# Cross attention on eight cores: two of the first seven loads issued from ScalarE's queue

## What was changed

Pieces 1 and 3 are issued from ScalarE, as the first thing in its program. SP issues the other five, then all the rest as before. Sizes, semaphores and waits are the same.

```diff
+ACT_LOADS = (1, 3)
...
         def _(sp):
             for n, (c, first, last) in enumerate(xq_pieces):
-                sp.dma_start(xq_raw[:, c, first:last], xT_Wq[c, :, first:last]).then_inc(xq_loaded[n], 16)
+                if n not in ACT_LOADS:
+                    sp.dma_start(xq_raw[:, c, first:last], xT_Wq[c, :, first:last]).then_inc(xq_loaded[n], 16)
...
+            for n in ACT_LOADS:
+                c, first, last = xq_pieces[n]
+                act.dma_start(xq_raw[:, c, first:last], xT_Wq[c, :, first:last]).then_inc(xq_loaded[n], 16)
 
             for n, piece in enumerate(xq_act):
                 if piece is not None:
```

## What the kernel has to compute

```python
# x, ctx: (16, 256, 512) float32; D = 512
Q = einsum('bqd,de->bqe', x,   Wq) + bq
K = einsum('bkd,de->bke', ctx, Wk) + bk
V = einsum('bkd,de->bke', ctx, Wv) + bv
attn = softmax(einsum('bqe,bke->bqk', Q, K), axis=-1)     # no scaling
out  = einsum('bqk,bke->bqe', attn, V) + x
```

## Baseline

| what | value |
|---|---|
| time, median of 2 runs | 58.35 us (58.14 to 58.55) |
| profiled execution: time / span of its slowest core | 56.66 us / 54.8 us |
| TensorE busy (share of the span), core of the page | 49.7 us (91%) |
| VectorE busy / ScalarE busy | 27.3 us (50%) / 22.3 us (41%) |
| read from / written to HBM, one core | 6.56 MB / 1.05 MB |
| loads of `xT_Wq` on the chain of waits | 11% of the span |
| steps of SP's queue (line 120) on the chain of waits | 2% of the span |

### Profiler output for the unedited kernel

How to read it: one execution, slowest core, us unless ns; L and a number is a source line. 1 busy time by engine, 2 the same in 40 slices (tenths; PEclk the granted TensorE clock), 3 DMA queues, 4 the chain that set the end, 5 groups by cost and what they waited for, 6 DMA issues and landing times.

```text
span 54.7 us, 640 instructions; the slowest of 8 cores (54.4 to 54.8 us)
## 1 busy us (share of the span) xinstructions
PE 49.7 (91%) x243; PEld 40.6 (74%) x243; DVE 27.3 (50%) x40; ACT 22.3 (41%) x37; POOL 8.7 (16%) x12
## 2 busy tenths in 40 slices
PE   4999694999999999999999999999999999999800
PEld 3765272888888888888888899998788888888600
DVE  0010635459685899999755052333045090665820
ACT  4441007393757799935554034444070521200000
POOL 4000000000000000893699900000000000000000
PEclk9999999999999999999999999999999999999997
DMA  0589899999999998740000000000000000005591
GB/s 0 172 210 127 249 299 321 313 366 338 311 353 326 398 308 310 232 135 36 0 0 0 0 0 0 0 0 0 0 0 0 0 12 0 0 0 192 198 326 52
DMA packets 3154, 7.64 MB, mean 140 GB/s; under 512 B 464, under 2 KB 1232, under 8 KB 3152
## 3 DMA queue, kind: packets, MB, share of 16 engines
q1 hardware_dynamic: 3152, 7.61, 43.4%
HBM read 6.56 MB, written 1.05 MB: 139 GB/s over the span
## 4 chain that ended last, share of the span: by engine, by line
PE 78%; DMA 11%; SPq 2%; ACT 2%; DVE 1%; issue 1%
PE bank L279 22%; PE bank L281 22%; PE bank L280 22%; DMA xq_raw<-in_xT_Wq_dram 11%; PE bank L303 4%; PE bank L307 3%; PE bank L311 3%; SPq L120 2%; ACT xq_hi L158 2%; PE bank L364 2%; DVE out_rows L272 1%
## 5 line engine op out<-in xcount | busy, mean ns | idle before, releaser
L210 DVE TENSOR_TENSOR v_lo<-bank,v_hi 128x512 fp32r<-128x512 f32 x4 | 2.8, 692 | 8.6 <-ACT v_hi L158 8.6
L158 ACT CAST xq_hi<-xq_raw 128x256 fp32r<-128x256 f32 (+3 forms) x6 | 4.0, 690 | 6.5 <-DMA xq_raw<-in_xT_Wq_dram 6.5
L279 PE MATMUL bank<-wv_hi,ck_hi 128*128 128x512 f32 x16 | 6.5, 403 | 0.0
L210 DVE TENSOR_TENSOR xq_lo<-xq_raw,xq_hi 128x384 fp32r<-128x384 f32 (+2 forms) x8 | 4.9, 669 | 2.9 <-ACT xq_hi L158 2.9
L148 POOL TENSOR_TENSOR wv_lo<-wv_raw,wv_hi 128x512 fp32r<-128x512 f32 x2 | 3.0, 1516 | 20.7 <-ACT wv_hi L158 20.7
L281 PE MATMUL bank<-wv_hi,ck_lo 128*128 128x512 f32 x16 | 6.3, 392 | 0.0
L280 PE MATMUL bank<-wv_lo,ck_hi 128*128 128x512 f32 x16 | 6.2, 390 | 0.0
L279 PE MATMUL bank<-ck_hi 128*128 128x512 f32 x16 | 6.2, 389 | 0.0
L280 PE MATMUL bank<-ck_lo,ck_hi 128*128 128x512 f32 x16 | 6.2, 389 | 0.0
L281 PE MATMUL bank<-ck_hi,ck_lo 128*128 128x512 f32 x16 | 6.2, 389 | 0.0
L210 DVE TENSOR_TENSOR ck_lo<-ck_raw,ck_hi 128x1024 fp32r<-128x1024 f32 x4 | 4.9, 1226 | 1.6 <-ACT ck_hi L158 1.4
(11 more groups left out here) (49 smaller groups left out, 89.7 us busy)
## 6 DMA issues: line engine op xcount, KB each, us to landing
ck_raw<-in_cT_Wk_dram SPq DMA_DIRECT2D x4, 512.0 KB, 10.1
xq_raw<-in_xT_Wq_dram SPq DMA_DIRECT2D x2, 512.0 KB, 7.7
wv_raw<-in_Wv_dram SPq DMA_DIRECT2D x2, 512.0 KB, 12.9
x_rows<-in_x_dram SPq DMA_DIRECT2D x1, 1024.0 KB, 16.9
out_dram<-out_rows SPq DMA_DIRECT2D x3, 256.0 KB, 2.1
xq_raw<-in_xT_Wq_dram SPq DMA_DIRECT2D x3, 192.0 KB, 2.6
xq_raw<-in_xT_Wq_dram SPq DMA_DIRECT2D x1, 320.0 KB, 6.0
bv_rows<-in_bv_dram SPq DMA_DIRECT2D x1, 256.0 KB, 14.1
```

The source lines that it names most:

```text
L158: nc.scalar.copy(hi, raw).then_inc(done, 1)
L210: nc.vector.tensor_tensor(lo, raw, hi.bitcast(F32), ALU.subtract).then_inc(done, 1)
L279: nc.tensor.matmul(dst, a_hi, b_hi, start=first, stop=False, skip_group_check=begun_in_halves)
```

## Forecast, written ahead of the run

The prediction took the kernel, where the change acts, to be bound by the arrival of the first chunks. From 58.35 us it took 0.3 us for earlier issues and added 0.25 us for sharing: 58.3 us, range 57.4 to 59.5 us.

## On the chip

Slower: a run takes 2.2% more time than it did.

| what | before | after |
|---|---|---|
| time, median | 57.73 us (10 runs, 57.10 to 59.58) | 59.13 us (11 runs, 58.18 to 59.99) |
| ratio after / before | | 1.0216, 95% interval 1.0148 to 1.0285 |
| profiled execution: spans of the eight cores | 54.4 to 54.8 us | 53.5 to 54.1 us on four, 56.8 to 57.3 us on four |

The change made the kernel slower by 2.2% (the ratio leaves disturbed executions out, so it isn't quite the quotient of the medians). The forecast was 58.3 us and no change: the time of 59.13 us lies in the range of 57.4 to 59.5 us, but the kernel before took 57.73 us in these runs, so a slowdown came where no change was forecast.

What follows compares the result with a forecast made beforehand.

Steps and rivals of the forecast that it cites:

- The failed step: At the start, pieces 1 and 3 take turns with pieces 0 and 2; piece 3 ends as now; 0.25 us lost.
- the bound on the gain: At chunk 1's start, at most 1.73 us can be won; after 0.81 us chunk 2's bytes, coming no sooner, hold the work.
- both queues share the engines: At the first loads, the 16 DMA engines are already busy, so earlier issues mostly meet a full queue; 0.3 us back.
- The named way to the other side: On ScalarE, issues stand behind its 1.28 us table load, delaying chunk 1's start by about 1.2 us, to 59.5 us.
- The chance of 0.25 for slower: For the whole kernel, slower by over 2% had chance 0.25, beside 0.62 for within 2% and 0.13 for faster.

## Afterwards

### Why the prediction was wrong

In the following, piece 0 is the first load (the first weights and 256 tokens, 192 KB), piece 1 the second (192 KB), piece 3 the fourth (320 KB), with which the second of the four chunks of the first product, chunk 1, begins. The change issues pieces 1 and 3 from ScalarE's queue.

**The failed step: sharing was priced on the wrong load.** The prediction reasoned that the pieces of the two queues would take turns row by row, and asked only when piece 3 would end; it put 0.25 us on that. The taking of turns is there, and piece 3 even came earlier (8.04 in place of 8.31 us on the slowest core, 6.2 to 6.8 us on the four fast ones). What paid was piece 0, the first thing that TensorE needs. With two queues its last rows were late on one core of each pair: TensorE could start on it at 6.29 in place of 3.96 us. The prediction had no term for piece 0 at all.

**The main cause of the measured loss** is piece 3 on the second queue beside piece 0. With only piece 1 moved to ScalarE the kernel took 0.9991 of the time before (interval 0.9927 to 1.0054); with pieces 1 and 3 moved, on the same chip, 1.0163 (1.0099 to 1.0227); with only piece 3 moved, 1.034 (4 runs, no interval). With piece 4, the rest of chunk 1's weights, in the place of piece 3 it was 1.0058 (0.9987 to 1.0129). The latest core started on piece 0 at 4.06 us in the kernel before, at 4.80 with piece 1 alone, at 5.05 with pieces 1 and 4, at 6.29 with the change and at 7.50 us with piece 3 alone. So any load on the second queue delays piece 0 somewhat, and piece 3 enough to cost time.

**The second missing term: TensorE's clock.** Where the prediction considered a delay, it priced it one for one, as a later start of chunk 1. On the late core TensorE idled 2.79 us before its first data and then ran chunk 0 at 0.43 us a matmul in place of 0.23 us, the 1.2 GHz level in place of that of 2.4 GHz. That is 1.90 us of a sum of 2.33 (later start) + 1.90 - 1.73 (the idle time ahead of chunk 1, gone) = 2.50 us between the two profiled executions; the medians are 1.4 us apart. With 36 warm-ups in place of 12, chunk 0 ran at full pace with the same late data, and the changed kernel took 59.55 against 59.70 us (0.9975, 4 runs, no interval); the kernel before with 36 took 1.0047 (0.9999 to 1.0094).

**What held in part: the bound on the gain.** The prediction said that after 0.81 us of gain chunk 2 would bind, as its bytes come no sooner. On the four favoured cores chunk 1 started 0.4 to 1.0 us earlier and the spans fell by 0.5 to 1.2 us, to between 53.5 and 54.1 us. On core 6, with the largest gain, the bytes of chunk 2 did come sooner (its cast began at 9.26 in place of 10.43 us) and didn't bind. Since the slowest core is what counts, nothing of it is seen.

**What held in part: both queues share the engines, but the order changes.** The Trainium skill, DMA: Bandwidth & Descriptors, section "Issuing engines are not separate DMA queues", says that loads issued by different engines run on the same 16 DMA engines and interleave. The trace agrees: from 2 to 4 us core 7 began 111 rows of piece 0 on SP's queue and 92 of piece 1 on ScalarE's. The prediction took from the sharing that an earlier issue mostly meets a full queue, and read 0.89 busy from 4 to 6 us as full; the same row has only 117 GB/s. The order did change: on three of the favoured cores piece 3 came 1.0 to 1.9 us earlier, and on the other four cores piece 0 came late.

**The named way to the other side didn't happen.** It was that the table load would hold ScalarE's issues to 2.0 us and cost 1.2 us. The issues went out at 0.73 us with the load behind them, and with the load put ahead of them by hand, at 0.80 us. The chance of 0.25 for slower was given for the wrong mechanism, and the upper end of the range stood on it too: that 59.13 us lies in the range is luck.

**What stays open.** Why the later core of a pair loses its share, what in piece 3 does it (its size, its rows of 2,560 B or its place in the order), and what the hole at 4 to 5 us is, no run settles. The two cores of a pair share an HBM domain of about 716 GB/s by the Trainium skill, HBM Reference, section "Specifications (TRN2)". The rows show up to 342 + 177 GB/s for a pair from 2 to 3 us, each core by its own clock, less than that, and no run with one core of a pair idle was made.

### What to carry to other kernels

Before moving a load to a second queue, ask which load the first matmul waits for, and what will now be in flight beside it: keep it alone until it is in, or put beside it only the load that is needed next (piece 1 alone cost nothing here, and won nothing). When you price a late start, look in the trace at TensorE's pace behind the idle stretch, and not only at the delay. And read the span of every core first: in the profiled execution the change helped four cores by 0.5 to 1.2 us and hurt four by 2.1 to 2.5 us, and what counted was the loss.

### What the runs showed of the hardware

- Two queues on each core made the cores of a pair unequal. By 4.0 us, 429 rows had begun on core 6 and 260 on core 7; with one queue, 369 and 373. The other three pairs read alike.
- Two loads in flight can move less in sum than one behind the other: with only piece 3 moved to ScalarE, its rows of 2,560 B beside those of 1,536 B of piece 0, the pairs of cores moved 201 to 336 GB/s from 2 to 3 us, where the kernel with pieces 1 and 3 moved, on the same chip, had 404 to 439.
- A load issued at 4.25 us from ScalarE, behind SP's full queue, began its first row 4.0 us later and was complete 9.8 us after the issue; the whole kernel took 67.14 in place of 59.69 us.
- A table load doesn't hold back the load instructions that follow it in ScalarE's program: they issued at 0.80 us, inside the table load from 0.73 to 2.01 us.
- How long TensorE had idled doesn't tell its pace alone: after 2.79 us its matmuls of 512 columns stood 0.43 us apart, after 1.31 us (piece 1 alone on ScalarE) 0.24 us, and after 0.78 us (piece 3 held back until piece 0 was in) 0.43 us again. With 2.5 to 2.8 us of idling, chunk 0 took 4.6 to 5.7 us on the late cores.
